# A decoder kernel's first loads reordered, and its feed-forward weight rounded later

## The chip, the cores and the metric

The kernel runs on one core of a Trainium2 chip. A core has five engines that run their own instruction streams and meet only at semaphores: TensorE (PE, matrix products and transposes), VectorE (DVE), ScalarE (ACT), GpSimd (POOL) and SyncE (SP, which here issues transfers). The metric is the device time of one execution in microseconds (us); less is better.

## The reference, cut to what matters

Two decoder layers run over x of 8 x 256 x 512 fp32 (8 sequences, called batches here). What the change touches is the first layer and the weight of its feed-forward part:

```python
x = x + attention(layernorm(x), W_qkv, W_o)        # 16 heads, causal, with a bias by distance
x = x + time_mixing(layernorm(x), ctx)             # a scan along the 256 positions
x = x + ffn(layernorm(x), weight)                  # below
...                                                # second layer: banded attention, cross attention, experts

def quant_dequant(flat):                           # blocks of 128 values
    s = max(abs(block)) / 448.0
    return fp8_e4m3(block / s) * s
def ffn(x, weight):
    return quant_dequant(x) @ quant_dequant(weight).T
```

So the 512 x 512 weight has to be rounded block by block (scale, round to 4 significant bits, scale back) and turned, before the first product of the feed-forward part. The two projections of the cross attention are rounded to int8 and turned likewise.

## The kernel before, in words

The program is written by hand, engine by engine, with explicit semaphores; what stands in an engine's list runs in that order. The order of DVE within a batch comes from a small list of slots: `order` (L962) puts extra work behind a step's maximum, from the tables `parts` (L969 to L978) and `PREP_AT` (L960).

**Loads.** SP issues all first transfers on one queue (L2554 to L2566): the constants, the feed-forward weight (`raw_f`, 1024 KB), batch 0 of x (512 KB), the attention's weights `Wqkv0` (3072 KB), two small vectors, the other seven batches of x (3584 KB, semaphore `s_x`), the output weights `Wo0` (1024 KB), the two int8 weights, bias rows and the first context tile.

**Head of the program.** DVE first runs `dve_prep` (L1895): two casts, then all of the rounding of `raw_f` (`through_fp8`, L1098: a maximum over blocks, two small operations, and six operations over 2048 values a partition). PE waits for it in `pe_prep` (L1935), turns the 16 blocks (L1930), and ACT copies the four full PSUM banks to `Wf` (L1957). Behind that, DVE takes batch 0's layer norm: `ln_stats` (L526) on DVE, three Newton passes for the inverse root on POOL (`ln_newton`, L538), `ln_apply` (L550) on DVE. PE then turns the normalised x (L685) as the first instruction of `pe_attention`, behind the waits for `Wqkv0`.

**Stage 1, attention and time mixing.** A batch is eight steps of one unit (four heads by 128 queries) each. In step i PE makes the scores of unit i, DVE their maximum (L894), ACT the exponentials (L843), PE turns the probabilities two steps later (L715) and multiplies them by the values three steps later (L755). Between them stand the projections of the same or the next batch, written to three PSUM banks. Each bank is given to its uses in the order of the plan (L509 to L517), and PE waits for `free[bank]` before it writes one again. In steps 1 to 5 of batch 0, bank 2 goes to the keys' last block, then `v` 0 (step 2), `v` 1 (step 3), the turned x of batch 1 (`x` 0, step 4), and its first query block (`q` 0, step 5). The two `v` are copied out by DVE (L953), the query block by DVE (L947), the turned x by ACT (L862). DVE also runs the layer norm of batch 1 in steps 1 (`stats`, L922, behind a wait for `s_x`) and 3 (`norm`), and the int8 rounding of the other two weights in steps 5 to 7 and in batch 1. The time mixing of a batch runs one to two batches behind its attention.

**From stage 1 to stage 2.** When the last batch of x is done, all engines pass `stage_over`. PE turns the int8 weights (`pe_prep_int8`) into four PSUM banks in turn, and ACT copies them out (`act_prep_int8`: L1955 four times, L1957 four times, one row copy L1965). In the same time DVE and POOL begin the feed-forward stage (`dve_linear`, L1977): norm, block steps, then ACT scales the blocks (L2026), DVE rounds them, ACT scales back (L2039), PE turns and multiplies by `Wf`. ACT reaches L2026 of the first batch only behind its weight copies. SP meanwhile loads the second layer's weights; `Wkv` is the second of them.

Of the kernel before, what the change touches and what calls it, by code (L numbers as in the profile page):

```python
# [17 lines left out]
U32 = mybir.dt.uint32  # L18
ALU = mybir.AluOpType
# [343 lines left out]
def decoder(nc, x_in, ctx_t, w_qkv0, w_o0, decay, first, w_ffn, w_qkv1, w_p1, b_p1, w_q, b_q, w_kv,  # L363
            b_k, b_v, w_p, b_p, w_gate, w0, w1, wo, consts_in, out):
    rows_dram = nc.dram_tensor("sorted_rows", (SLOT_TILES * P, ROW), F32).ap()
    with ExitStack() as ctx:
# [61 lines left out]
        KH0 = area(W, 18432, KT_D, 4 * T).rearrange("p j (h k) -> p j h k", k=T)  # L428
# [450 lines left out]
        def dve_attention(dve, ch, st):  # L879
# [34 lines left out]
            def work(kind, n, b):  # L914
# [10 lines left out]
                if kind == "prep":  # L925
                    return dve_prep_int8(dve, ch, n // 3, n % 3)
# [33 lines left out]
            PREP_AT = {(0, 5): [0], (0, 6): [1], (0, 7): [2], (1, 1): [3], (1, 2): [4], (1, 3): [5]}  # L960
# [27 lines left out]
            ch.fresh()  # L988
            if st.causal:
                dve_wkv_start(dve, ch)  # L990
            ln_stats(dve, ch, st, 0)
            normalise_x(0)
# [104 lines left out]

        def through_fp8(dve, ch, src, tmp, top, inverse, n):  # L1098

            ch.done(fp8_steps(dve, ch, src, top, inverse))  # L1100
            ch.done(dve.tensor_tensor(src, src, over_block(inverse, n), ALU.mult))
            ch.done(fp8_round(dve, ch, src, tmp))
            return dve.tensor_tensor(src, src, over_block(top, n), ALU.mult)

# [777 lines left out]
        raw_f, raw_q, raw_p = (area(W, 10240 + 2048 * i, KT_D, D) for i in range(3))  # L1882
# [12 lines left out]
        def dve_prep(dve, ch):  # L1895
# [3 lines left out]
            dve.wait_ge(prep_loaded[0], 16)  # L1899
            through_fp8(dve, ch, raw_f.rearrange("p a (b c) -> p (a b) c", c=P), prep_tmp, blockmax, blockinv,  # L1900
                        16).then_inc(prep_ready[0], 1)
# [33 lines left out]
        def pe_prep(pe):  # L1935
            pe.wait_ge(s_consts, 16)
            pe.wait_ge(ident_ready, 1)
            pe_turn_weights(pe, 0, raw_f, ident, 0)
            pe.wait_ge(prep_free, KT_D)

        def pe_prep_int8(pe):
# [19 lines left out]
        def act_prep_int8(act):  # L1961
# [591 lines left out]
        def _(sp):  # L2553
            sp.dma_start(cst[:, :], consts_in).then_inc(s_consts, 16)  # L2554
            sp.dma_start(raw_f, w_ffn).then_inc(prep_loaded[0], 16)
            sp.dma_start(X[:, 0:TT, :], x_in[:, 0:TT, :]).then_inc(s_x0, 16)
            sp.dma_start(Wqkv0, w_qkv0).then_inc(s_w, 16)
            for dst, src in ((NEG_EXP, decay), (FIRST, first)):
                sp.dma_start(col[:, dst:dst + 4], src).then_inc(s_small, 16)
            sp.dma_start(X[:, TT:NT, :], x_in[:, TT:NT, :]).then_inc(s_x, 16)  # L2560
            sp.dma_start(Wo0, w_o0).then_inc(s_wo, 16)
# [11 lines left out]
            for dst, src in ((Wqkv1, w_qkv1), (Wkv, w_kv)):  # L2573
                sp.dma_start(dst, src).then_inc(s_w2, 16)
# [47 lines left out]
        def _(act):  # L2622
            ch = Chain(act, c_act)
            act_take_weights(act, Wf, 0)
# [108 lines left out]
```

## Time and profile before

| | |
|---|---|
| median of 3 runs | 2505.57 us (2504.89 to 2507.59) |
| the profiled execution | 2508.92 us |
| its span in the trace | 2506.8 us |
| PE busy | 2196.1 us, 88% of the span |
| DVE busy | 1754.1 us, 70% |
| ACT busy | 1202.0 us, 48% |
| POOL busy | 666.8 us, 27% |

The span runs from the first to the last recorded instruction; 2.1 us of the execution lie outside it. Busy shares are means over stages of different kinds: the head of the program (up to 32 us) and the change from stage 1 to stage 2 (around 631 us) are short stretches in which PE hardly works, and the shares say nothing of them. They are read from the timeline.

### The profile page before, as it was taken

The page shows a single profiled execution, that of the slowest core. Times are in us where ns is not written, and L with a number is a line of the kernel's source. Part 1 is how long each engine was busy: PE and PEld are TensorE (multiplying, and loading weights), DVE is VectorE, ACT ScalarE, POOL GpSimd, SP SyncE. Part 2 cuts the span into 40 slices and gives each one's busy share as a digit, 9 for nine tenths or more (in the row PEclk, how much of TensorE's full clock was granted, in tenths as well). Part 3 has the DMA queues.
Part 4 walks back from the last instruction along what each step waited for, and adds up shares of the span by engine and source line. Part 5 has one row for each costly group of instructions (what it writes and reads, how often), then busy time and mean ns, then how long its engine had stood idle before and what let it go on. Part 6 is the DMA issues. An engine that isn't in the chain of part 4 may idle for free.

```text
span 2506.8 us, 35603 instructions
## 1 busy us (share of the span) xinstructions
PE 2196.1 (88%) x11480; PEld 1695.8 (68%) x11480; DVE 1754.1 (70%) x2731; ACT 1202.0 (48%) x2230; POOL 666.8 (27%) x876
## 2 busy tenths in 40 slices
PE   5999999992668999999579999974499999999997
PEld 3666666651326778887348878864388888888885
DVE  3467777778763666666455767434399999999996
ACT  2444444440534333433223343311388888888884
POOL 1022111112431101000121211013335555545453
PEclk9999999985789999999789999755699999999998
DMA  5000000000600000000053333134313331333110
GB/s 215 1 1 9 8 8 8 8 9 9 265 1 13 13 14 16 12 13 19 13 106 81 86 81 89 23 159 165 103 42 131 145 137 65 121 143 126 53 42 8
DMA packets 85461, 160.60 MB, mean 64 GB/s; under 512 B 39482, under 2 KB 64314, under 8 KB 81152
## 3 DMA queue, kind: packets, MB, share of 16 engines
q1 hardware_dynamic: 68448, 113.75, 14.6%
q0 software_dynamic: 11312, 35.55, 3.9%
q10 hardware_dynamic: 5616, 10.23, 1.4%
q8 instruction: 47, 0.77, 0.1%
q14 instruction: 38, 0.31, 0.0%
HBM read 98.51 MB, written 33.18 MB: 53 GB/s over the span
## 4 chain that ended last, share of the span: by engine, by line
PE 75%; DVE 11%; POOL 5%; issue 4%; ACT 3%; DMA 1%; SPq 1%; DVEq 0%; ACTq 0%; POOLq 0%; PEldq 0%
PE ps L679 22%; PE ps L2377 8%; PE ps L2379 8%; PE ps L2378 8%; PE ps L1129 4%; PE ps L1448 3%; PE ps L755 3%; PE ps L729 3%; PE ps L1151 2%; PE ps L1460 1%; DVE small L1684 1%; PE ps L715 1%; PE ps L2372 1%; PE ps L685 1%; POOL sorted_rows L2237 1%
## 5 line engine op out<-in xcount | busy, mean ns | idle before, releaser
L2491 DVE TENSOR_TENSOR ring<-W,ring 128x1024 fp32r<-128x1024 f32 x390 | 467.2, 1244 | 30.6 <-ACT ring_last L2451 19.1
L2451 ACT CAST ring<-W 128x1024 fp32r x390 | 397.6, 1052 | 124.5 <-PE ps L2379 114.4
L679 PE MATMUL ps<-scr,W 128*128 128x256 f32 (+1 forms) x1408 | 335.3, 382 | 9.9 <-DVEq L1746 4.1
L679 PEld LDWEIGHTS ps<-scr,W 128*128 128x128 f32 (+1 forms) x1408 | 249.5, 187 | 45.7 <-DVEq L1746 6.0
L679 PE MATMUL ps<-W,scr 128*128 128x512 f32 x512 | 241.4, 615 | 5.1 <-DVEq L1746 2.1
L2377 PE MATMUL ps<-ring,rows_turned 128*128 128x512 f32 x546 | 217.2, 398 | 6.4 <-DVE ring L2491 6.4
L542 POOL TENSOR_TENSOR small<-small 128x2 f32<-128x2 f32 x144 | 40.0, 278 | 680.1 <-DVE small L535 672.6
L2379 PE MATMUL ps<-ring,rows_turned 128*128 128x512 f32 x546 | 214.5, 393 | 0.0
L2378 PE MATMUL ps<-ring,rows_turned 128*128 128x512 f32 x546 | 214.3, 392 | 0.0
L2535 POOL TENSOR_SCALAR scr<-scr,cst 128x512 f32<-128x512 f32 x38 | 134.5, 3540 | 201.5 <-ACT scr L2434 201.4
L679 PEld LDWEIGHTS ps<-W,scr 128*128 128x128 f32 x512 | 95.8, 196 | 105.7 <-issue 96.2
L843 ACT ACTIVATE scr<-ps,small 128x128 f32<-128x128 f32 (+1 forms) x256 | 104.1, 419 | 122.1 <-DVE small L894 122.0
L1225 ACT COPY scr<-ps 128x512 f32<-128x512 f32 x64 | 37.4, 585 | 219.8 <-PE ps L1140 219.8
L1129 PEld LDWEIGHTS ps<-scr,W 128*128 128x128 f32 x1024 | 122.6, 192 | 3.3
L2377 PEld LDWEIGHTS ps<-ring,rows_turned 128*128 128x128 f32 x546 | 103.4, 189 | 27.7 <-issue 7.0
L1448 PE MATMUL ps<-W 128*128 128x33 f32 x768 | 121.5, 292 | 0.0
L1129 PE MATMUL ps<-scr,W 128*128 128x48 f32 x1024 | 120.4, 271 | 0.0
L2379 PEld LDWEIGHTS ps<-ring,rows_turned 128*128 128x128 f32 x546 | 103.2, 189 | 21.8
L2378 PEld LDWEIGHTS ps<-ring,rows_turned 128*128 128x128 f32 x546 | 103.5, 190 | 20.7
L1239 ACT ACTIVATE W<-ps,cst 128x256 f32<-128x256 f32 x256 | 96.7, 492 | 38.5 <-PE ps L679 38.5
L1448 PEld LDWEIGHTS ps<-W 128*128 128x128 f32 x768 | 114.3, 217 | 0.9 <-ACT W L1619 0.3
L2537 POOL TENSOR_TENSOR cst<-cst,scr 128x512 f32<-128x512 f32 x38 | 107.0, 2817 | 10.7 <-DMA cst<-out_x,cst 7.9
(295 smaller groups left out, 4698.5 us busy)
## 6 DMA issues: line engine op xcount, KB each, us to landing
W<-in_w SPq DMA_DIRECT2D x16, 2048.0 KB, 11.9
W<-in_wo SPq DMA_DIRECT2D x8, 2048.0 KB, 17.4
sorted_rows<-scr POOLq DMA_DIRECT2D x1, 10062.0 KB, 44.3
rowb<-sorted_rows ACTq DMA_DIRECT2D x39, 256.0 KB, 2.7
query_rows<-q_high SPq DMA_DIRECT2D x64, 128.0 KB, 3.0
key_rows<-k_high SPq DMA_DIRECT2D x64, 128.0 KB, 3.2
W<-in_w_qkv SPq DMA_DIRECT2D x2, 3072.0 KB, 12.9
W<-in_ctx_t SPq DMA_DIRECT2D x8, 512.0 KB, 3.6
```

Source lines behind the costliest of these rows:

```text
L679: last = pe.matmul(o, w(k), x(k), start=(k == 0), stop=(k == KT_D - 1))
L843: last = act.activation(PR[:, u % 2, h, 0:nk], scores_at(st, u)[:, h // 2, h % 2, :], ACT.Exp, bias=negmax[:, u % 2, h:h + 1], accum_out=r ...
L1129: last = pe.matmul(o[:, b * WIDE:(b + 1) * WIDE], QBD[:, g * NBLK + b, :, :].rearrange("p h q -> p (h q)"), bKT[:, j, BLK * b:BLK * b + WI ...
L1239: last = act.activation(QBD[:, (2 * n + h // 4) * NBLK:(2 * n + h // 4 + 1) * NBLK, h % 4, :], o[:, 0:T].rearrange("p (b q) -> p b q", b=N ...
L1448: last = pe.matmul(ps[:, 6 + j // 2, c:c + DH0 + 1], cPT[:, k, 4 * j + h, t * P:(t + 1) * P], cV[par][k][:, 4 * j + h, :], start=(k == 0), ...
L2377: pe.matmul(o, x[0], w[0], start=start, stop=False)
L2378: pe.matmul(o, x[1], w[0], start=False, stop=False)
L2379: return pe.matmul(o, x[0], w[1], start=False, stop=stop)
L2451: act.copy(ring[slot][:, 0, :], chunk_of_weights(off[c >= UPS], c)).then_inc(ex["chunk_high"], 1)
L2491: dve.tensor_tensor(ring[slot][:, 1, :], chunk_of_weights(off[c >= UPS], c), ring[slot][:, 0, :].bitcast(F32), ALU.subtract).then_inc(ex[" ...
L2535: ch.done(pool.tensor_scalar(YS, YS, gate_of[:, i:i + 1], None, ALU.mult))
L2537: ch.done(pool.tensor_tensor(XR, XR, YS, ALU.add))
```

## The change

The loads are issued in another order: constants, batch 0 of x, `Wqkv0`, the two vectors, `Wo0`, then `raw_f`, then the rest of x. The rounding of `raw_f` is cut in four pieces, which DVE runs in steps 1 to 4 of batch 0, in the slot behind the step's maximum. The 16 transposes of PE and the four copies of ACT for `Wf` go behind stage 1, ahead of those for the int8 weights. `raw_f` lies elsewhere in the buffer `W`, so that it survives stage 1; `KH0` (the keys of stage 1) makes room, and `Wkv`, which is loaded over `raw_f`, now waits until PE has turned it. DVE multiplies the decay column by -1 (L582) behind batch 0's norm instead of ahead of it.

```diff
-        KH0 = area(W, 18432, KT_D, 4 * T).rearrange("p j (h k) -> p j h k", k=T)
+        KH0 = area(W, 20480, KT_D, 4 * T).rearrange("p j (h k) -> p j h k", k=T)
...
-            PREP_AT = {(0, 5): [0], (0, 6): [1], (0, 7): [2], (1, 1): [3], (1, 2): [4], (1, 3): [5]}
+            PREP_AT = {(0, 1): [6], (0, 2): [7], (0, 3): [8], (0, 4): [9], (0, 5): [0], (0, 6): [1], (0, 7): [2], (1, 1): [3], (1, 2): [4], (1, 3): [5]}
...
             ch.fresh()
+            ln_stats(dve, ch, st, 0)
+            normalise_x(0)
             if st.causal:
                 dve_wkv_start(dve, ch)
-            ln_stats(dve, ch, st, 0)
-            normalise_x(0)
...
-        raw_f, raw_q, raw_p = (area(W, 10240 + 2048 * i, KT_D, D) for i in range(3))
+        raw_f, raw_q, raw_p = (area(W, at, KT_D, D) for at in (17420, 12288, 14336))
...
-            dve.wait_ge(prep_loaded[0], 16)
-            through_fp8(dve, ch, raw_f.rearrange("p a (b c) -> p (a b) c", c=P), prep_tmp, blockmax, blockinv,
-                        16).then_inc(prep_ready[0], 1)
+
+        def dve_prep_fp8(dve, ch, part):
+
+            src, bits = raw_f.rearrange("p a (b c) -> p (a b) c", c=P), prep_tmp
+            if part == 0:
+                dve.wait_ge(prep_loaded[0], 16)
+                ch.done(fp8_steps(dve, ch, src, blockmax, blockinv))
+                ch.done(dve.tensor_tensor(src, src, over_block(blockinv, 16), ALU.mult))
+            elif part == 1:
+                ch.done(dve.tensor_scalar(bits.bitcast(U32), src.bitcast(U32), 0x7F800000, None, ALU.bitwise_and))
+                ch.done(dve.tensor_scalar(bits, bits, 2.0 ** -6, 1.5 * 2.0 ** 20, ALU.max, ALU.mult))
+            elif part == 2:
+                ch.done(dve.tensor_tensor(src, src, bits, ALU.add))
+                ch.done(dve.tensor_tensor(src, src, bits, ALU.subtract))
+            else:
+                dve.tensor_tensor(src, src, over_block(blockmax, 16), ALU.mult).then_inc(prep_ready[0], 1)
...
         def pe_prep(pe):
             pe.wait_ge(s_consts, 16)
             pe.wait_ge(ident_ready, 1)
+
+        def pe_prep_weights(pe):
             pe_turn_weights(pe, 0, raw_f, ident, 0)
-            pe.wait_ge(prep_free, KT_D)
-
-        def pe_prep_int8(pe):
             pe_turn_weights(pe, 1, int_q, ident_b, KT_D)
...
-        def act_prep_int8(act):
+        def act_prep_weights(act):
+            act_take_weights(act, Wf, 0)
             act_take_weights(act, WqI, KT_D)
...
             sp.dma_start(cst[:, :], consts_in).then_inc(s_consts, 16)
-            sp.dma_start(raw_f, w_ffn).then_inc(prep_loaded[0], 16)
             sp.dma_start(X[:, 0:TT, :], x_in[:, 0:TT, :]).then_inc(s_x0, 16)
             sp.dma_start(Wqkv0, w_qkv0).then_inc(s_w, 16)
...
+            sp.dma_start(Wo0, w_o0).then_inc(s_wo, 16)
+            sp.dma_start(raw_f, w_ffn).then_inc(prep_loaded[0], 16)
             sp.dma_start(X[:, TT:NT, :], x_in[:, TT:NT, :]).then_inc(s_x, 16)
-            sp.dma_start(Wo0, w_o0).then_inc(s_wo, 16)
...
-            for dst, src in ((Wqkv1, w_qkv1), (Wkv, w_kv)):
-                sp.dma_start(dst, src).then_inc(s_w2, 16)
+            sp.dma_start(Wqkv1, w_qkv1).then_inc(s_w2, 16)
+            sp.wait_ge(prep_full, KT_D)
+            sp.dma_start(Wkv, w_kv).then_inc(s_w2, 16)
...
         def _(act):
             ch = Chain(act, c_act)
-            act_take_weights(act, Wf, 0)
             act.wait_ge(s_small, 16 * 2)
```

On DVE, from the head of the program to batch 0's first query block, the order before is this (L1085 to L1103 are the rounding, L529 the statistics of batch 0, L553 its norm):

```order
L1085 TENSOR_REDUCE small<-W 128x16
L1086 TENSOR_SCALAR small<-small 128x16
L1087 RECIPROCAL small<-small 128x16
L1101 TENSOR_TENSOR W<-W,small 128x2048
L1093 TENSOR_SCALAR scr<-W 128x2048
L1094 TENSOR_SCALAR scr<-scr 128x2048
L1095 TENSOR_TENSOR W<-W,scr 128x2048
L1096 TENSOR_TENSOR W<-W,scr 128x2048
L1103 TENSOR_TENSOR W<-W,small 128x2048
```

These nine instructions stood ahead of everything of batch 0; they are gone from there.

On DVE in steps 1 to 5 of batch 0 the order now is this (L894 is a step's maximum, L953 copies a `v` out, L553 is batch 1's norm, L947 the query block; the line numbers are those of the changed file):

```order
L535 TENSOR_SCALAR small<-small 128x2
L1085 TENSOR_REDUCE small<-W 128x16
L1086 TENSOR_SCALAR small<-small 128x16
L1087 RECIPROCAL small<-small 128x16
L1898 TENSOR_TENSOR W<-W,small 128x2048
L894 TENSOR_REDUCE small<-ps 128x4
L1900 TENSOR_SCALAR scr<-W 128x2048
L1901 TENSOR_SCALAR scr<-scr 128x2048
L953 COPY scr<-ps 128x512
L894 TENSOR_REDUCE small<-ps 128x4
L553 TENSOR_SCALAR scr<-X,small 128x512 x2
L1903 TENSOR_TENSOR W<-W,scr 128x2048
```

Before, L535, the two maxima, the copy L953 and the norm stood there with nothing between them; the second half of piece three, the second `v`, the maximum of step 4 and the last piece follow in the same manner.

On ACT, at the change from stage 1 to stage 2, the difference is this (L1955 and L1957 are now L1959 and L1961, L1965 is L1970, L2026 is L2031):

```order
-L1955 COPY W<-ps 128x4x4x32 x4
-L1957 COPY W<-ps 128x512 x4
-L1965 COPY rowb<-ps 128x512
-L2026 ACTIVATE scr<-scr,small 128x128 x8
...
+L1961 COPY W<-ps 128x512 x4
+L1959 COPY W<-ps 128x4x4x32 x4
+L1961 COPY W<-ps 128x512 x4
+L1970 COPY rowb<-ps 128x512
+L2031 ACTIVATE scr<-scr,small 128x128 x8
```

Four copies from PSUM now stand ahead of the others, and so ahead of the first scaling of the feed-forward stage.

## Rows read from the trace of the kernel before

**Rows 1.** The page's fourth part: the chain that ended last, by engine.
```profile
PE 75%; DVE 11%; POOL 5%; issue 4%; ACT 3%; DMA 1%; SPq 1%; DVEq 0%; ACTq 0%; POOLq 0%; PEldq 0%
```

**Rows 2.** Timeline at the head: start, duration, instruction, [idle before, releaser]; DMA issues: us to landing.
```profile
2.11 0.57 SPq L2557 DMA_DIRECT2D W<-in_w_qkv  x1
3.74 0.44 SPq L2560 DMA_DIRECT2D X<-in_x  x1
...
W<-in_w_qkv SPq DMA_DIRECT2D x1, 3072.0 KB, 14.0
X<-in_x SPq DMA_DIRECT2D x1, 3584.0 KB, 21.3
...
6.98 2.29 DVE L1085 TENSOR_REDUCE small<-W 128x16 f32<-128x2048 f32 x1 [2.05 <-DMA W<-in_w_ffn]
```

**Rows 3.** Timeline at the head, DVE: the rounding, and batch 0's statistics.
```profile
12.12 1.23 DVE L1093 TENSOR_SCALAR scr<-W 128x2048 uint32<-128x2048 uint32 x1
14.64 2.29 DVE L1095 TENSOR_TENSOR W<-W,scr 128x2048 f32<-128x2048 f32 x1
19.30 2.29 DVE L1103 TENSOR_TENSOR W<-W,small 128x2048 f32<-128x2048 f32 x1
26.35 1.28 DVE L529 BATCH_NORM_STATS2 small<-X 128x6 f32<-128x512 f32 x2
```

**Rows 4.** PE's first work: timeline, and windows (stretch, length, PE busy, matmuls, clock, DMA).
```profile
21.74 3.65 PE L1930 MATMUL ps<-cst,W 128*128 128x128 f32 x16 [21.74 <-DVE W L1103]
32.36 1.94 PE L685 MATMUL ps<-cst,scr 128*128 128x128 f32 x8 [6.97 <-DVE scr L553]
...
34.98:38.38 3.40, 3.40 (x9) 1.00 0.04 17
38.38:41.90 3.52, 3.51 (x17) 1.00 0.00 0
```

**Rows 5.** Timeline of batch 0, steps 1 to 5: DVE and PE.
```profile
55.48 0.17 DVE L535 TENSOR_SCALAR small<-small 128x2 int32<-128x2 int32 x1
56.75 0.69 DVE L894 TENSOR_REDUCE small<-ps 128x4 f32<-128x512 f32 x1 [1.10 <-PE ps L733]
60.45 0.69 DVE L953 COPY scr<-ps 128x512 f32<-128x512 f32 x1 [3.01 <-PE ps L679]
62.20 3.60 PE L679 MATMUL ps<-W,scr 128*128 128x512 f32 x8
66.91 0.60 PE L685 MATMUL ps<-cst,scr 128*128 128x128 f32 x4
70.34 1.22 DVE L894 TENSOR_REDUCE small<-ps 128x4 f32<-128x1024 f32 x1 [3.82 <-PE ps L733]
73.79 0.42 DVE L947 TENSOR_SCALAR scr<-ps 128x256 f32<-128x256 f32 x1 [2.23 <-PE ps L679]
```

**Rows 6.** Timeline: ACT's last `Wf` copy at the head; then the change of stages.
```profile
25.42 0.59 ACT L1957 COPY W<-ps 128x512 f32<-128x512 f32 x1 [0.27 <-PE ps L1930]
...
631.66 1.89 PE L1930 MATMUL ps<-scr 128*128 128x128 bf16 x16 [0.94 <-DVEq L938]
632.37 4.70 ACT L1955 COPY W<-ps 128x512 bf16<-128x512 bf16 x4 [26.42 <-PE ps L1930]
639.72 0.59 ACT L1965 COPY rowb<-ps 128x512 f32<-128x512 f32 x1 [0.77 <-PE ps L1947]
641.33 2.44 ACT L2026 ACTIVATE scr<-scr,small 128x128 f32<-128x128 f32 x8 [1.02 <-DVE small L1087]
649.22 1.00 DVE L553 TENSOR_SCALAR scr<-X,small 128x512 f32<-128x512 f32 x2 [1.47 <-POOL small L545]
```

**Rows 7.** PE in the feed-forward stage, behind a gap: timeline, and windows as above.
```profile
676.78 8.55 PE L2055 MATMUL ps<-W,scr 128*128 128x512 f32 x16 [2.73 <-DVE X L1996]
698.33 7.11 PE L2055 MATMUL ps<-W,scr 128*128 128x512 f32 x16 [2.72 <-DVE X L1996]
...
676.78:685.16 8.38, 8.38 (x16) 0.83 0.00 0
```

More of the change, by code:

```diff
@@ L925, in work @@
                 if kind == "prep":
-                    return dve_prep_int8(dve, ch, n // 3, n % 3)
+                    return dve_prep_int8(dve, ch, n // 3, n % 3) if n < 6 else dve_prep_fp8(dve, ch, n - 6)
                 if kind in WKV_STEPS:
@@ L1096, in fp8_round @@
             return dve.tensor_tensor(src, src, tmp, ALU.subtract)
[L1098 to L1103, printed above, removed]
         def pe_banded(pe):
@@ L2628, in _ @@
             stage_over(act, 1)
-            act_prep_int8(act)
+            act_prep_weights(act)
             act_linear(act)
@@ L2667, in _ @@
             stage_over(pe, 1)
-            pe_prep_int8(pe)
+            pe_prep_weights(pe)
             pe_linear(pe)
```

## The prediction

> **What bounds the kernel now.** First the chain by engine: TensorE (PE) carries 75% of it [rows 1], so a change on another engine counts only where PE waits for it. Then the timeline at the two places where PE hardly works.
>
> At the head PE begins the attention at 32.36 us, behind an idle gap that VectorE (DVE) ends [rows 4]. Followed backwards: DVE starts batch 0's statistics at 26.35, because it spent 6.98 to 21.59 on rounding the feed-forward weight (19.30 + 2.29), and then had to wait for ScalarE (ACT), whose last copy of the turned weight ends at 26.01 and which stands ahead of the exponential of the decay column [rows 3, 6]. The attention's own weights had been there since 2.11 + 14.0 = 16.11 [rows 2]. So 16 us of the head go to a weight that is first multiplied by in the feed-forward stage, behind 631.66.
>
> At the change of stages the last sum of x releases PE at 631.66, ACT copies weights until 640.31, idles 1.02, and scales the first blocks at 641.33; DVE's norm of the second batch, at 649.22, had waited 1.47 for GpSimd [rows 6]. These two idle times are all the cover there is for more copies.
>
> **The head: what goes.** PE's start now needs `Wqkv0` and batch 0's norm. The rest of x lands at 3.74 + 21.3 = 25.04, 8.93 us behind `Wqkv0`, for 3584 KB: 401 KB a us [rows 2]. Without 1024 KB (2.55 us) of feed-forward weight ahead of it, `Wqkv0` lands at 16.11 - 2.55 = 13.6. Batch 0 of x lands at 6.98 - 2.55 + 512/401 = 5.7. From there the statistics, the Newton passes and the norm need what they needed before, 32.36 - 26.35 = 6.0, plus three small DVE operations that I put at under 1 us (an estimate from the 0.17 of a small one in [rows 5]; at most they took 26.35 - 21.59 = 4.8, which would put PE's start at 16.5). That is 12.7, so `Wqkv0` is the later, by about one microsecond. The decay column's exponential comes behind that load too, but DVE now asks for it only behind the norm. PE starts at 13.7: gain 32.36 - 13.7 = 18.7. Bounds: 32.36 - 16.5 = 15.9 with the small operations at their most, or 16.2 if the order of issue did not move the landing at all; no more than 19.1, since even at a rate one tenth higher 4200 KB do not land before 13.3.
>
> The 16 early transposes do not have to be replaced as a warm-up: PE idled 6.97 behind them, and its first projections ran slowly nevertheless (9 matmuls in 3.40 us, then 17 in 3.52, though the clock row shows 1.00 in both) [rows 4]. The slow start moves with the work; I cost it at nothing.
>
> **The head: what could now be late.** The rest of x has two 1024 KB transfers ahead of it instead of one: 25.04 + 2.55 = 27.6. DVE waits for it ahead of the statistics of batch 1, which ended at 55.65 and take about 2 us: needed at 53.7 - 18.7 = 35. Seven microseconds to spare. The feed-forward weight lands ahead of it, and is asked for after it. Both are free; if the cover went, DVE's whole queue would stand, the maxima with it, and PE behind them.
>
> **Batch 0: what comes in.** DVE's rounding is cut where its rows begin: A 12.12 - 6.98 = 5.14, B 14.64 - 12.12 = 2.52, C 19.30 - 14.64 = 4.66, D 2.29 us; together 14.61 [rows 2, 3]. They are not all hidden, since `v` 0, `v` 1, the turned x of batch 1 and its first query block share one bank, and DVE empties it of both `v`. I walk through it in the old times [rows 5]:
> - A starts at 55.48 + 0.17 = 55.65, ends 60.79. The maximum of step 2 (0.69) waits for it: 61.5 instead of 57.4. ACT's exponentials come 4 us late, but PE wants them only two steps on.
> - B until 64.0; the copy of `v` 0 (0.69) until 64.7, where it had begun at 60.45. PE needs the bank for `v` 1, which had started at 62.20: PE stalls 2.5 us.
> - Maximum of step 3 (0.69), norm of batch 1 (1.00, the duration of the same line in [rows 6]), C: 64.7 + 0.69 + 1.00 + 4.66 = 71.1. The copy of `v` 1 until 71.8. PE needs the bank for the turned x, which had started at 66.91 and now would at 69.4: it stalls again, to a sum of 71.8 - 66.9 = 4.9.
> - The maximum of step 4 is now ready from PE at 70.34 + 4.9, ends at 76.5; D until 78.8. The first query block is ready from PE at 73.79 + 4.9 = 78.7: no stall.
>
> So the price is 4.9, and it stays, since PE had no gap in these steps to make it up. Bounds: 0 (every piece hidden, if banks come free otherwise than I read) and 14.6 (nothing hidden). I take the walk, as each of its times has a row. GpSimd's Newton passes for batch 1 run beside A; twelve of them with statistics and norm fit into the head's 6.0 us, and now nearly 10 lie between statistics and norm, so they are free unless A and B block GpSimd almost throughout.
>
> **The change of stages: what comes in.** PE turns 16 fp32 blocks and ACT makes four copies ahead of the int8 ones. At the head the same work took 26.01 - 21.74 = 4.27 from PE's first transpose to ACT's last copy [rows 4, 6]. Before, ACT got its first bank 632.37 - 631.66 = 0.71 after PE's start. So ACT's chain moves by 4.27 - 0.71 = 3.6. Of that 1.02 goes into ACT's idle time: the first scaling is 2.5 late. DVE's rounding behind it is as late, and of that 1.47 goes into its wait for GpSimd, whose passes do not depend on ACT: 1.1 us remain. Bounds: 0 and 4.3 (no cover). Less than nothing is excluded, since work is only added to that chain. `Wkv` and the 32 small transfers queued behind its new wait on SyncE start some 4 us later; PE asks for them when the feed-forward stage is over, behind the sums of eight batches, of which rows 7 show two 21 us apart. The cover is tens of microseconds; without it PE would wait up to 4 us.
>
> **Sum.** -18.7 + 4.9 + 1.1 = -12.7. The profiled execution took 2508.92, with a span of 2506.8; the change would make these 2496.2 and 2494.1. The median of the runs is 3.35 us below the profiled one, so it comes to 2505.57 - 12.7 = 2492.9. The forecast's own range, with the lower bound on the gain and one microsecond on each other term, is 2491 to 2497.
>
> **Rivals.**
> 1. DVE's rounding hides entirely. For it: rows 5 show DVE waiting 3.01 and 3.82 for PE. Against: these waits are shorter than A and C. It gives 2492.9 - 4.9 = 2488.0.
> 2. The rounding is exposed whole, moved and not hidden: 2492.9 + (14.6 - 4.9) = 2502.6, no change that can be told. For it: A and C both end behind the instruction that PE waits for. Against: PE has 3.6 us of `v` 1 and more of the scores to run meanwhile.
> 3. Each stall in batch 0 costs a fall of PE's clock as well. Of two gaps of 2.73 and 2.72 in the feed-forward stage, one was followed by 16 matmuls in 8.55 with a granted clock of 0.83, a mean between the levels of 2.4 and 1.2 GHz; the other by the same in 7.11 [rows 7]. A fall costs 1.4, two of them 2.9: 2495.8. The Trainium skill (TensorE: Matmul & The Clock Gate, section "HAM oscillation — how this bites in real kernels") says that idle time between groups of matmuls sets the array back to its lower rate, which is paid again each time. By that rule the sum would be this rival's, by the second gap of the rows the forecast's; the trace agrees in one case of two.
> 4. The lower level holds on through batch 0: slower. There the head's rows give 3.40/9 against 3.52/17 us a matmul, a factor of 1.8. From `v` 1 at 62.20 to the query block at 73.79 are two steps, 5.8 each; five steps at 1.8 are 0.8 x 29 = 23 us more: 2516. It makes the kernel slower from 12.7/0.8 = 16 us of PE work at the low level on. Against: at the head PE left its slow pace after 3.4 us of unbroken work.
>
> **Chances.** Forecast 0.62; rival 1 0.12; rival 2 0.09; rival 3 0.14; rival 4 0.03. By 0.2%, 5 us, a measurement of this kernel can tell a change from none, so faster means below 2500.6: the forecast, rivals 1 and 3, and a little of what lies between these and rival 2, 0.89. Same 0.08, slower 0.03. The range takes in rivals 1 and 3 and reaches towards rival 2: 2487 to 2499.
>
> **What would show it.** In the profile after: PE's first instruction is the turn of x, at 13.7; if it is at 16, the loads did not move. The `v` 1 projection starts at 46.0 (64.7 - 18.7) with an idle gap of about 2.5, released by DVE's copy, and the turn of batch 1's x at 53.1 behind a second one of similar length; without gaps rival 1 holds, with gaps of 5 and more rival 2. Windows over the `v` 1 projection and the steps behind it show the clock: 1.00 for the forecast, less for rivals 3 and 4. The last sum of x releases PE at 631.66 - 13.8 = 617.9. ACT's first scaling is 12.2 behind that instead of 9.7, and the second batch's norm 18.7 instead of 17.6. Later stages keep their lengths. If one is longer or shorter by over 1 us, the sum was made over too few places.

## The result: 10.6 us less, and where they came from

The changed kernel took 2495.59 us (median of 8 runs, 2490.04 to 2501.64) against 2506.17 us of the kernel before on the same chip: a ratio of 0.9957, 95% interval 0.9946 to 0.9968, or 8.0 to 13.5 us less. Timed again later beside the kernel before it took 2493.11 against 2506.31, a ratio of 0.9948 (0.9935 to 0.9961). The prediction, 2492.9 or 12.7 us less, lies in both intervals.

The profiled execution took 2494.51 us with a span of 2492.5 us, 14.3 us below the span before. The page's first part tells of no such change. PE is as busy as before, and the chain that ended last is 75% PE again, as in [rows 1].

```profile
PE 2196.6 (88%) x11480; PEld 1693.8 (68%) x11480; DVE 1752.5 (70%) x2731; ACT 1202.7 (48%) x2230; POOL 676.0 (27%) x876
```

**The head.** Timeline of the changed kernel (start, duration, instruction, [idle before, releaser]), with the landing of the attention's weights (KB, us from issue) at its place:

```profile
1.64 0.43 SPq L2561 DMA_DIRECT2D W<-in_w_qkv  x1
W<-in_w_qkv SPq DMA_DIRECT2D x1, 3072.0 KB, 12.3
...
11.68 1.00 DVE L553 TENSOR_SCALAR scr<-X,small 128x512 f32<-128x512 f32 x2 [3.35 <-POOL small L545]
14.13 1.94 PE L685 MATMUL ps<-cst,scr 128*128 128x128 f32 x8 [14.13 <-DMA W<-in_w_qkv]
15.22 0.20 ACT L2631 ACTIVATE col<-col 128x4 f32<-128x4 f32 x1 [13.21 <-DMA col<-in_first]
16.75 7.04 PE L679 MATMUL ps<-scr,W 128*128 128x256 f32 x24 [0.68 <-ACT scr L862]
24.30 5.57 PE L679 MATMUL ps<-scr,W 128*128 128x256 f32 x24 [0.52 <-DVE scr L947]
```

`Wqkv0` lands at 1.64 + 12.3 = 13.94, and releases PE at 14.13 instead of 32.36 [rows 4]: a gain of 18.23. Batch 0's norm is done at 12.68, 1.26 ahead of the weights. ACT copies the turned x from 15.33 on, behind the exponential of the decay column, which had waited for a small vector queued behind the weights. PE's projections of batch 0 come in groups; the first 24 begin at 16.75, and the second 24, a landmark in what follows, at 24.30.

**Batch 0.** Timeline of DVE and PE in steps 1 to 4, then windows over PE's second `v` (stretch, length, PE busy, matmuls, granted clock, DMA share, GB/s):

```profile
37.47 2.28 DVE L1085 TENSOR_REDUCE small<-W 128x16 f32<-128x2048 f32 x1
40.28 2.29 DVE L1898 TENSOR_TENSOR W<-W,small 128x2048 f32<-128x2048 f32 x1
45.72 0.69 DVE L953 COPY scr<-ps 128x512 f32<-128x512 f32 x1
47.84 2.29 DVE L1903 TENSOR_TENSOR W<-W,scr 128x2048 f32<-128x2048 f32 x1
50.16 2.29 DVE L1904 TENSOR_TENSOR W<-W,scr 128x2048 f32<-128x2048 f32 x1
52.48 0.69 DVE L953 COPY scr<-ps 128x512 f32<-128x512 f32 x1
...
46.47 5.40 PE L679 MATMUL ps<-W,scr 128*128 128x512 f32 x8 [2.20 <-DVE scr L953]
53.23 0.66 PE L685 MATMUL ps<-cst,scr 128*128 128x128 f32 x4
...
46.47:48.00 1.53, 1.53 (x3) 0.78 0.00 0
48.00:50.00 2.00, 2.00 (x3) 0.50 0.00 0
```

Both stalls that the prediction's walk through batch 0 forecast are here, both released by DVE's copy of a `v`. The first shows as 2.20 ahead of the second `v`. That projection took 5.40 instead of 3.60 [rows 5], with the clock at 1.2 GHz (0.50), and hardly a gap is left ahead of the turn of batch 1's x. In the second profile of the same kernel the clock stayed up, and the second stall shows as a gap:

```profile
24.98 5.56 PE L679 MATMUL ps<-scr,W 128*128 128x256 f32 x24 [0.52 <-DVE scr L947]
...
47.13 3.70 PE L679 MATMUL ps<-W,scr 128*128 128x512 f32 x8 [2.20 <-DVE scr L953]
...
53.89 0.66 PE L685 MATMUL ps<-cst,scr 128*128 128x128 f32 x4 [1.77 <-DVE scr L953]
```

The price of batch 0, by which it takes longer than before, is the same, since the turn waits for DVE's copy either way: from the second 24 projections to the turn are 53.23 - 24.30 = 28.93 in the one trace and 53.89 - 24.98 = 28.91 in the other, where the kernel before took 66.91 - 42.41 = 24.50 (its row is shown below). That is 4.4.

**The change of stages.** Timeline of PE, ACT and DVE, to be read beside [rows 6]:

```profile
619.15 3.68 PE L1935 MATMUL ps<-cst,W 128*128 128x128 f32 x16 [0.94 <-DVEq L938]
...
623.35 4.71 ACT L1959 COPY W<-ps 128x512 bf16<-128x512 bf16 x4
631.20 2.44 ACT L2031 ACTIVATE scr<-scr,small 128x128 f32<-128x128 f32 x8
637.53 1.00 DVE L553 TENSOR_SCALAR scr<-X,small 128x512 f32<-128x512 f32 x2
640.26 2.45 ACT L2031 ACTIVATE scr<-scr,small 128x128 f32<-128x128 f32 x8 [0.16 <-DVE small L1087]
```

ACT has no idle time left ahead of its first scaling, and the wait for GpSimd ahead of the second batch's norm is gone. Both covers are spent.

**The whole, by landmarks.** SP's load of the second context tile (L2570 before, L2575 now) stands some batches behind the head, so its distance to the second 24 projections carries the whole price of batch 0. The kernel before, then the changed one:

```profile
42.41 5.56 PE L679 MATMUL ps<-scr,W 128*128 128x256 f32 x24 [0.52 <-DVE scr L947]
...
227.30 0.35 SPq L2570 DMA_DIRECT2D W<-in_ctx_t  x1
```

```profile
213.68 0.35 SPq L2575 DMA_DIRECT2D W<-in_ctx_t  x1
```

Each kernel was profiled twice, and each stretch is read from the same rows of the four timelines. "Start" is PE's first turn of x, "stage end" is SP's load of the second layer's weights, "banded" GpSimd's clearing of a buffer at that stage's start, "gate" the load of the gate's weight:

| stretch, us | before | again | changed | again |
|---|---|---|---|---|
| to the start | 32.36 | 32.15 | 14.13 | 14.01 |
| start to second 24 projections | 10.05 | 10.33 | 10.17 | 10.97 |
| these to the second context load | 184.89 | 184.90 | 189.38 | 189.35 |
| context load to stage end | 404.33 | 406.66 | 405.45 | 406.42 |
| stage end to the second scaling | 20.32 | 20.31 | 21.13 | 21.14 |
| second scaling to banded | 90.77 | 89.08 | 89.13 | 89.07 |
| banded to gate | 924.25 | 923.32 | 923.32 | 918.48 |
| gate to the end | 839.83 | 837.95 | 839.79 | 838.16 |

Rows one, three and five repeat to 0.2 us in these pairs and carry the change: -18.2, +4.5 and +0.8. The others differ as much between two profiles of one kernel as between the two kernels. For the second profiles it had been expected that the 2.20 gap returns, that `v` 1 then takes 5.4 or 3.6 without a change in the lead (by how much the second context load comes earlier than in the kernel before), and that the later stages differ. This came; only the stage end of the kernel before, 634.04, lay outside the 631 to 633 named for it.

### The profile page after: what moved, and what is told of

The parts are those of the page before. It is cut to its first block, busy times and chain, and to the rows that moved or that the text cites. A ratio compares the mean times of both kernels' runs of the same rounds, so it can differ in the third digit from the quotient of the medians.

```text
span 2492.5 us, 35607 instructions
## 1 busy us (share of the span) xinstructions
PE 2196.6 (88%) x11480; PEld 1693.8 (68%) x11480; DVE 1752.5 (70%) x2731; ACT 1202.7 (48%) x2230; POOL 676.0 (27%) x876
## 4 chain that ended last, share of the span: by engine, by line
PE 75%; DVE 11%; POOL 4%; issue 4%; ACT 3%; DMA 2%; SPq 1%; DVEq 0%; ACTq 0%; POOLq 0%; PEldq 0%
PE ps L679 22%; PE ps L2382 8%; PE ps L2384 8%; PE ps L2383 8%; PE ps L1121 4%; PE ps L1440 3%; PE ps L755 3%; PE ps L729 3%; PE ps L1143 2%; PE ps L715 1%; PE ps L1452 1%; DVE small L1676 1%; PE ps L2377 1%; PE ps L685 1%; POOL sorted_rows L2242 1%
## 5 line engine op out<-in xcount | busy, mean ns | idle before, releaser
L2384 PEld LDWEIGHTS ps<-ring,rows_turned 128*128 128x128 f32 x546 | 103.2, 189 | 21.7
```

Source lines behind the costliest of these rows:

```text
L2384: return pe.matmul(o, x[0], w[1], start=False, stop=stop)
```

## The experiments

**The old order of loads, all else as changed.** 

```diff
+            sp.dma_start(raw_f, w_ffn).then_inc(prep_loaded[0], 16)
             sp.dma_start(X[:, 0:TT, :], x_in[:, 0:TT, :]).then_inc(s_x0, 16)
...
             sp.dma_start(X[:, TT:NT, :], x_in[:, TT:NT, :]).then_inc(s_x, 16)
+            sp.dma_start(Wo0, w_o0).then_inc(s_wo, 16)
```

> The changed kernel with the loads issued in the order of the kernel before (feed-forward weight second, output weights behind the rest of x); all else as changed. Theory (the head is bound by the landing of the attention's weights): PE's first turn of x waits for that landing and starts at 16.2 to 16.6 us instead of 14.13; batches 2 to 5 run 2.1 to 2.5 us less early than in the changed kernel, 11.1 to 11.5 us ahead of the kernel before instead of 13.6. Rival (the head is bound by the statistics, Newton passes and norm, and the loads are free): start and lead as in the changed kernel.

Measured: PE starts at 16.09, just ahead of the expected 16.2; the second context load is at 215.95, a lead of 11.35; the time of the one execution is 2493.59. Against the profiled execution of the changed kernel the order of the loads is worth 16.09 - 14.13 = 2.0 us of the 18.2. The landing varies, though: in the seven traces of this study that load `Wqkv0` whole and ahead of the feed-forward weight, PE starts between 13.31 and 14.13, 13.8 in the mean, so 2.0 to 2.8 is what can be said. The other 16.3 come from taking the rounding, and the turns and copies behind it, out of the head. Batch 0's stretch is 189.37, a price of 4.5 as with the new order: the feed-forward weight is not late in either.

**Without the rounding.**

```diff
-                ch.done(fp8_steps(dve, ch, src, blockmax, blockinv))
...
-                dve.tensor_tensor(src, src, over_block(blockmax, 16), ALU.mult).then_inc(prep_ready[0], 1)
+                dve.sem_inc(prep_ready[0], 1)
```

This kernel turns the weight unrounded, so it computes its feed-forward part with another weight.

> The changed kernel with all nine rounding operations of the feed-forward weight left out (it is turned unrounded, so the feed-forward part is computed with another weight). Theory (what batch 0 loses, it loses to these operations in DVE's queue): no gap of PE ahead of the second v, which runs in 3.6 us and not in 5.4, and batches 2 to 5 are 18.1 us ahead of the kernel before, the whole lead that PE has at its first instruction, against 13.6 in the changed kernel. Rival (batch 0 loses because it now runs beside the loads that are still landing until 33 us, or because the early transposes no longer warm PE): a loss of 1 us or more stays, lead 17 or less.

Measured: 184.92 from the second 24 projections to the context load, 0.03 more than before, a lead of 18.06 as expected, and 2481.2 us in one execution. All of the 4.5 of batch 0 is the rounding. That keys and weight lie elsewhere, that loads still land and that the early turns are gone costs nothing there. Of the 13.1 us by which its span is below that of the changed kernel's profiled execution, 4.4 are there at the context load and 8.1 arise behind the start of the banded stage, where equal code scatters (next section).

**Without the third piece.**

```diff
             elif part == 2:
-                ch.done(dve.tensor_tensor(src, src, bits, ALU.add))
-                ch.done(dve.tensor_tensor(src, src, bits, ALU.subtract))
+                pass
```

Here too the weight stays unrounded.

> The changed kernel without the two operations of piece C (add and subtract of the rounding constant; the weight stays unrounded). Theory (PE's gap of 2.2 us ahead of the second v is made by A and B, the projection behind it then runs at the lower clock, 5.4 instead of 3.6 us, and C lies beside that slow projection): the gap and the slow projection stay, only some 0.3 us come back, lead 13.8 to 14.2. Rival 1 (the walk of the prediction: the clock does not matter, C makes a second gap of its own): lead 13.6 + 2.0 = 15.6 or more. Rival 2 (the slow projection is C's doing, by contention for SBUF): the projection takes 3.6 us again, lead 15.6 or more as well, told from rival 1 by the projection's duration.

Measured: the clock stayed at 2.4 GHz in `v` 1, which took 3.70, and the copy of it came as soon as it was done (timeline, PE and DVE):

```profile
47.09 3.70 PE L679 MATMUL ps<-W,scr 128*128 128x512 f32 x8 [2.20 <-DVE scr L953]
...
50.83 0.69 DVE L953 COPY scr<-ps 128x512 f32<-128x512 f32 x1 [2.28 <-PE ps L679]
```

The price of batch 0 fell from 4.5 to 187.37 - 184.89 = 2.5. So pieces A and B cost 2.5 and piece C another 2.0, as the walk had it. The lead, 15.0, lies between the 13.8 to 14.2 of the theory and the 15.6 of its rivals, as the head of this trace was 0.6 slower (second 24 projections at 24.93). The reading that the slow `v` 1 is what costs, and piece C is hidden beside it, fell: with C left in, the second profile of the changed kernel has a `v` 1 at full clock and the whole price of 4.45. By the same profile C does not make `v` 1 slow either. This kernel's time, 2496.18 in one execution, is above the 2494.51 of the changed kernel's profiled execution, although it was 1.4 us ahead of it at the context load; from single times a difference of that size cannot be read.

**Seven pieces that fit DVE's waits.** The same nine operations, of which the first three stay one piece, are spread by the room in front of each copy.

```diff
+            PREP_FIRST = {(0, 5): [12]}
+            PREP_LAST = {(0, 3): [9, 10]}
-            PREP_AT = {(0, 1): [6], (0, 2): [7], (0, 3): [8], (0, 4): [9], (0, 5): [0], ...
+            PREP_AT = {(0, 1): [6], (0, 2): [7], (0, 3): [8], (0, 4): [11], (0, 5): [0], ...
...
```

> The changed kernel with the same nine operations in seven pieces in other slots: maximum, scale and inverse behind the maximum of step 1, the first product behind that of step 2, the masking behind the norm in step 3, scaling of the mask and the addition behind the copy of the second v in step 3, the subtraction behind the maximum of step 4, the last product behind the copy of the first query block in step 5. Theory (only what stands ahead of the copies of both v costs): by the times of the trace before, the copy of the first v ends at 62.2, just when PE wants the bank, all others are in time; no gap over 0.3 us, the second v in 3.6 us at clock 1.00, lead 17.6 to 18.1 us. Rival (14.6 us more of DVE in five steps cannot be hidden, it is put off): PE stalls later in steps 4 to 7, lead 13 to 16.

Measured: 185.30, a price of 0.4 instead of 4.5, and 2488.24 us against 2506.67, one execution of each; the lead is 17.68, as expected. DVE copies `v` 0 ahead of PE's need, and `v` 1 follows without a gap:

```profile
43.20 0.69 DVE L953 COPY scr<-ps 128x512 f32<-128x512 f32 x1
...
44.11 3.60 PE L679 MATMUL ps<-W,scr 128*128 128x512 f32 x8
```

So in these steps the total of DVE's work is not what costs; where it is cut and placed is.

**The same, with the attention's weights in three loads.** PE waits for the part that it multiplies by, ahead of its first query, key and value projection.

```diff
-            sp.dma_start(Wqkv0, w_qkv0).then_inc(s_w, 16)
+            for part in range(3):
+                sp.dma_start(Wqkv0[:, :, part * D:(part + 1) * D], w_qkv0[:, :, part * D:(part + 1) * D]).then_inc(s_wp[part], 16)
```

> The kernel with the finer slots of e4_slots, and the attention's weights loaded as three transfers (queries, keys, values, 1024 KB each), for each of which PE waits only at the first projection that uses it. Theory (with the weights out of the way the head is bound by batch 0's norm): PE's first turn at 12.6 to 12.8 us instead of 13.3 to 14.1, the first projection right behind it; lead in batches 2 to 5 18.3 to 19.4 us over the kernel before (13.6 in the changed kernel); median 2487 to 2491, ratio to the kernel before 0.9925 to 0.994. Rival (loads by column pieces land more slowly, or PE's slow start eats what it gains): first turn as before or lead no better than e4_slots, 17.7.

Measured: 2490.02 us (median of 6), ratio 0.9940 (0.9923 to 0.9958); the context load is at 209.36, against 209.62 without the split. The lead is 17.9, below the 18.3 to 19.4 expected, though PE starts at 12.63 as forecast. It then waits for ACT:

```profile
12.63 1.94 PE L686 MATMUL ps<-cst,scr 128*128 128x128 f32 x8 [12.63 <-DVE scr L554]
16.62 6.89 PE L680 MATMUL ps<-scr,W 128*128 128x256 f32 x24 [2.05 <-ACT scr L865]
...
15.40 0.20 ACT L2643 ACTIVATE col<-col 128x4 f32<-128x4 f32 x1 [13.39 <-DMA col<-in_first]
```

ACT's copies stand behind the exponential, and its vector behind the weights. The wait for the weights had covered this one.

**That vector first.**

```diff
             sp.dma_start(X[:, 0:TT, :], x_in[:, 0:TT, :]).then_inc(s_x0, 16)
+            for dst, src in ((NEG_EXP, decay), (FIRST, first)):
+                sp.dma_start(col[:, dst:dst + 4], src).then_inc(s_small, 16)
             for part in range(3):
...
-            for dst, src in ((NEG_EXP, decay), (FIRST, first)):
-                sp.dma_start(col[:, dst:dst + 4], src).then_inc(s_small, 16)
```

> The kernel of e5 (finer pieces, weights in three parts), with the loads of the two small vectors moved from behind the attention's weights to ahead of them, right behind batch 0's x. In e5 TensorE turned x at 12.63 but got its first projection only at 16.62, because ScalarE's copies of the turned x stand behind the exponential of the decay column, which began at 15.40, when the vector had landed behind the weights. Theory: that queue is the whole reason why e5 gained only 0.1 to 0.3 us over e4. Then ScalarE's exponential is done long before 12.6, the first projection starts at 12.63 + 1.94 + 0.68 = 15.3, the second 24 at 22.7 instead of 24.02, and the lead over the kernel before at the second batch's context load grows from 17.9 to 19.2 us. Rival: TensorE's slow start takes it back (it lasts by the time and not by the work), the second 24 begin at 23.5 or later and the lead stays below 18.5. Second rival: the two loads cost 2.2 us of issue on SyncE ahead of the weights, so the weights' first part lands later and the first projection waits for it, at 16 or later.

Measured: 2488.58 us (median of 6, 2482.88 to 2498.35), ratio 0.9925 (0.9904 to 0.9947).

```profile
12.32 1.94 PE L686 MATMUL ps<-cst,scr 128*128 128x128 f32 x8 [12.32 <-DVE scr L554]
14.94 8.30 PE L680 MATMUL ps<-scr,W 128*128 128x256 f32 x24 [0.68 <-ACT scr L865]
23.75 5.57 PE L680 MATMUL ps<-scr,W 128*128 128x256 f32 x24 [0.52 <-DVE scr L950]
```

The wait for ACT is down to the 0.68 that the kernel before has too, and the loads are not late: the theory's cause was right. Its gain was not: the first 24 projections took 8.30 where they had taken 6.89, the second 24 began at 23.75 and not at 22.7, and the context load at 209.11 leads by 18.2. That is the first rival: PE's slow start took the gain back in this trace. How far it always does, one trace cannot tell, as the first 24 take from 6.92 to 7.91 in the nine other traces that have neither a warm-up nor the longer wait for ACT.

**A warm-up ahead of it.** On top of the last kernel, PE turns the identity 32 times while it waits for x.

```diff
             pe.wait_ge(s_consts, 16)
             pe.wait_ge(ident_ready, 1)
+            for n in range(32):
+                pe.transpose(ps[:, WORK + causal.bank("x", 0), (n % 4) * P:(n % 4 + 1) * P], ident, ident)
```

> The kernel of e7, with 32 turns of the identity ahead of TensorE's first turn of x, from the landing of the constants (about 4.7) to about 12, into the bank that the turned x overwrites. In the kernel before 16 turns of the weight stood there, 6.97 us ahead of the turn of x. Theory A (the prediction, which cost the missing warm-up at nothing): the slow start moves with the work, from the turn of x to the second 24 projections it is 10.0 to 11.0 us as in all runs so far, and the time is that of e7. Theory B: TensorE's slow start is spent by any unbroken work, so the first 24 projections take 5.6 us instead of 7 to 7.9, the second 24 begin 1.5 to 2.3 us earlier than in e7, and the lead at the second batch's context load grows by as much.

Measured: 2488.44 us (median of 6, 2485.08 to 2491.62), ratio 0.9929 (0.9913 to 0.9944). Timeline of PE, then one window in the warm-up and one over the turn of x:

```profile
5.25 6.57 PE L1955 MATMUL ps<-cst 128*128 128x128 f32 x32 [5.25 <-DVE scr L1898]
12.44 1.06 PE L686 MATMUL ps<-cst,scr 128*128 128x128 f32 x8 [0.61 <-DVE scr L554]
14.29 5.45 PE L680 MATMUL ps<-scr,W 128*128 128x256 f32 x24 [0.79 <-ACT scr L865]
20.25 5.57 PE L680 MATMUL ps<-scr,W 128*128 128x256 f32 x24 [0.52 <-DVE scr L950]
...
6.00:8.00 2.00, 2.00 (x11) 1.00 1.00 379
12.00:14.00 2.00, 1.06 (x8) 1.00 1.12 415
```

Theory B: the turn of x took 1.06 instead of 1.94, the first 24 projections 5.45 instead of 8.30, and the second 24 began 3.5 us earlier, more than the 1.5 to 2.3 expected. Part of this is the trace that it is set against: from PE's turn of x to the second 24 are 7.8 here, 11.4 there and 10.05 to 11.0 in the other traces without a warm-up (that with the longer wait for ACT left out), so the warm-up is worth 2.2 to 3.6. The context load, at 205.59, leads the kernel before by 21.7, 3.5 more than without the warm-up. In the median of the time these 3.5 do not show; the two kernels' intervals overlap, and the six times of the kernel without it reach over 15 us. Whether later stages take the 3.5 back or only hide them in their scatter stays open.

**The warm-up alone, in the changed kernel.** 42 turns of the identity, all else as changed.

> The changed kernel with one addition: 42 turns of the identity ahead of TensorE's first turn of x, from 5.25 to about 13.9 (at 0.205 us each, as the 32 of e8 took), into the bank that the turned x overwrites. The loads are as in the changed kernel, so the attention's weights still release the turn of x at about 14.0. Theory B of e8 (the slow start is spent by any unbroken work): the first 24 projections take 5.45 us instead of 7.04, ScalarE's copies come as early as there, and the second 24 begin at 14.0 + 7.8 = 21.8 instead of 24.30 to 24.98; the lead over the kernel before at the second batch's context load is 15.5 to 16.5 us instead of 13.0 to 13.6, and the time about 2.5 us below that of the changed kernel. Rival: what e8 gained came from the loads in three parts and the earlier start and not from the turns; then the second 24 begin at 24 or later here.

Measured: 2490.94 us (median of 6), ratio 0.9934 (0.9918 to 0.9949). Timeline and windows of PE:

```profile
5.17 6.59 PE L1944 MATMUL ps<-cst 128*128 128x128 f32 x42 [5.17 <-DVE scr L1890]
13.32 1.09 PE L685 MATMUL ps<-cst,scr 128*128 128x128 f32 x8 [1.56 <-DMA W<-in_w_qkv]
15.21 7.13 PE L679 MATMUL ps<-scr,W 128*128 128x256 f32 x24 [0.79 <-ACT scr L862]
22.86 5.57 PE L679 MATMUL ps<-scr,W 128*128 128x256 f32 x24 [0.52 <-DVE scr L947]
...
15.00:17.00 2.00, 1.79 (x5) 0.68 1.01 414
17.00:19.00 2.00, 2.00 (x6) 0.50 1.13 481
```

Neither expectation holds as a whole. The turn of x ran fast, 1.09, so the turns of the identity do what the earlier start might have done. But they ended sooner than reckoned (the 42 took 6.59, where the 32 had taken 6.57), 1.56 us of idle time lay ahead of the turn and 0.79 behind it, and the clock fell to 1.2 GHz (0.50) during the first projections: 7.13, about as long as without a warm-up. From start to second 24 projections are 9.5, between the 7.8 of the warmed and the 10.05 to 11.4 of the other kernels; the lead at the context load (212.25) is 15.05.

**The set of turns and copies at the change of stages, twice.**

```diff
             pe_turn_weights(pe, 0, raw_f, ident, 0)
-            pe_turn_weights(pe, 1, int_q, ident_b, KT_D)
+            pe_turn_weights(pe, 0, raw_f, ident, KT_D)
+            pe_turn_weights(pe, 1, int_q, ident_b, 2 * KT_D)
```

> The changed kernel with the turn of the feed-forward weight done twice at the change of stages: 16 more transposes and four more copies by ACT, at the same place. Theory (ACT's copies stand ahead of the first scaling, and the first set has used up the cover of ACT's and DVE's idle time): the first scaling comes 12.07 + 3.4 = 15.5 us behind the end of stage 1 (9.70 in the kernel before, 12.07 in the changed one), the second batch's scaling 21.13 + 3.4 = 24.5 (20.32, 21.13). Rival (the copies are hidden beside DVE's and GpSimd's work): the second scaling stays within 0.5 us of 21.13.

Measured: 2496.06 us. ACT's chain:

```profile
635.34 2.44 ACT L2033 ACTIVATE scr<-scr,small 128x128 f32<-128x128 f32 x8
644.39 2.44 ACT L2033 ACTIVATE scr<-scr,small 128x128 f32<-128x128 f32 x8 [0.16 <-DVE small L1087]
```

The stage ended at 620.76. Against the second profile of the changed kernel the second set moved the first scaling by 14.58 - 12.08 = 2.50 and the second by 23.63 - 21.14 = 2.49. That is less than the 3.4 expected for a set, but nothing of it is hidden; the first set had moved the second scaling by 0.8 only. The cover was 1.02 on ACT and 1.47 on DVE [rows 6], and the first set used it up.

## Why the prediction held, and where it missed

| term, us | predicted | profiled | profiled again |
|---|---|---|---|
| head, to PE's start | -18.7 | -18.2 | -18.1 |
| slow start of PE | 0 | +0.1 | +0.6 |
| batch 0 | +4.9 | +4.5 | +4.5 |
| change of stages | +1.1 | +0.8 | +0.8 |
| sum | -12.7 | -12.8 | -12.2 |

- **Head.** The bound was named rightly: `Wqkv0`, by about one microsecond over the norm (1.26). It landed at 13.94 instead of 13.6, and PE started at 14.13 instead of 13.7; over the seven traces with this order of loads it starts at 13.8 in the mean. The 2.55 taken off for the weight ahead of it lies within the 2.0 to 2.8 of the experiment with the old loads.
- **Luck at the head.** The prediction let only DVE wait for the decay column's exponential. ACT's copies of the turned x stand behind it too, and its vector landed at 15.23 (2.63 + 12.6). ACT's first copy began 1.20 behind PE's turn of x, against 1.18 before, so the wait that was not looked at cost next to nothing; with PE 1.5 earlier it showed as 2.05 in place of 0.68.
- **Loads that could be late.** The rest of x landed at 28.8 (4.18 + 24.6) where 27.6 was forecast, and DVE took its statistics at 35.59: the cover held.
- **Slow start.** "The slow start moves with the work" held: 10.2 and 11.0 now against 10.1 and 10.3 before, although the 16 early turns are gone. Over the seven traces of the study in which PE's start waits for `Wqkv0` without a warm-up it is 10.2 to 11.0, 10.7 in the mean, so half a microsecond may belong to the missing turns; two traces of the kernel before are too few to tell. The kernels with a warm-up show why they had been of little help: they ended at 25.39, 6.97 ahead of the turn of x [rows 4], and that turn took the 1.94 of a cold start, where it takes 1.06 behind a warm-up that ends 0.61 ahead.
- **Batch 0.** Both stalls came at the named instructions. `v` 1 was forecast at 46.0 and began at 46.47; the turn of batch 1's x at 53.1 and began at 53.23. Without piece C one stall remained, at 2.5, as walked. The walk was 0.4 too dear, mostly because it added up the durations of DVE's short operations, which in the trace follow one another more closely: from the copy of `v` 0 to piece C are 47.84 - 45.72 = 2.12, where the walk has 0.69 + 0.69 + 1.00 = 2.38. Rival 1 (hidden) and rival 2 (whole) fell.
- **Clock.** The forecast held 1.00 over `v` 1. In the profile it was 0.50, so the fall that rival 3 speaks of came once, and took 5.40 - 3.70 = 1.7 us where the rival had 1.4. Its price did not come: the turn of x waits for DVE's piece C, and the slow projection lies beside that. Rival 4's lower level did not hold on: the clock is 1.00 again from 51 us. The Trainium skill (TensorE: Matmul & The Clock Gate, section "HAM oscillation — how this bites in real kernels") tells of a kernel in which waits of about 3 to 5 us between groups of matmuls set the array back each time. The waits here are shorter than those, and the trace agrees only in part. Of the 6 traces that have this 2.20 gap, 3 show a fall: the first profile of the changed kernel, the one with the old loads and the one with the warm-up alone have a `v` 1 of 5.40; the second profile, the one without piece C and the one with the doubled turns have one of 3.70.
- **GpSimd beside DVE.** The Newton passes stayed off the path, although one operation was held for 2.22 us (below).
- **Change of stages.** The mechanism was right, ACT's idle time and DVE's wait as the only cover; the first scaling is 12.07 behind the stage's end (12.2 forecast), the second batch's norm 18.40 (18.7 forecast). The stage's end itself was forecast at 617.9 and came at 619.1, and at 620.8 in the second profile: that is the next point.
- **"Later stages keep their lengths" is the step that failed.** They do not keep them between two profiles of one kernel: 4.84 us between banded and gate for the changed one, 2.33 from context load to stage end for the one before. By the prediction's own test, over 1 us, the sum would have been made over too few places; as unchanged kernels fail it against themselves, the test was too sharp. Two of the experiments' kernels, whose code there is the same, show it best (banded and gate of the one with the vectors first, then of the warm-up alone):

```profile
728.69 6.92 POOL L1375 MEMSET W<- 128x8192 f32 x1
1656.82 0.34 SPq L2603 DMA_DIRECT2D scr<-in_w_gate  x1
```

```profile
728.61 6.92 POOL L1367 MEMSET W<- 128x8192 f32 x1
1645.37 0.33 SPq L2593 DMA_DIRECT2D scr<-in_w_gate  x1
```

928.1 us against 916.8. Nearly all of it is PE taking longer over the same work: in these two stretches PE is busy 838.10 and 827.45 us with the same 5025 recorded matmuls, at a mean granted clock of 0.92 and 0.93. In the two profiles of the changed kernel it is 835.19 and 829.69 for 5040 matmuls, a difference of 5.50 beside the 4.84 of the stretch. So the scatter goes with the clock, which spends more time at its lower level in one execution than in another; what decides that was not taken apart. It makes up 4.84 of the 4.9 us between the two profiled spans of the changed kernel, and is large enough for the measured 10.6 and 13.2 to differ from the 12.7 and from each other; that it is the reason there is argued, not shown.

The kernels that keep the change and mend what it left (finer pieces, then the weights in three parts, the small vectors ahead of them, and a warm-up) took 2488.24 (one execution), 2490.02, 2488.58 and 2488.44 us. Their times do not tell them apart.

## What to carry to other kernels

Work that is moved into an engine's idle time has to be cut by the room in front of each instruction that another engine waits for: four pieces cost 4.5 us, the same work in seven pieces at other places 0.4. Before a load is split or moved, follow each engine's list to the next wait; behind the one that is removed stands another (here a 2 KB vector), and behind that PE's slow start. If PE has time to spare ahead of its first work, let it do something that ends just as the real work can begin: turns that ended 0.6 us ahead saved 2.2 to 3.6 us at the head, turns that ended 7 us ahead about half a microsecond, if anything, and those that ended 1.6 us ahead lost a good part of their gain to a fall of the clock. In the time of the whole kernel the gain of the warm-up did not show.

## What the runs showed of the hardware that was not expected

- **The granted clock does not show the slow start.** Its rows read 1.00 from the first instruction on, yet the same eight turns of x take 1.94 cold and 1.06 warm, and 24 projections 8.30 and 5.45. In later stretches the row does show it: 0.50 where `v` 1 took 5.40.
- **Equal gaps, unequal falls.** The 2.20 gap ahead of `v` 1 was followed by a fall in three traces and by none in three; gaps of 1.56 and 0.79 were followed by one behind a warm-up.
- **GpSimd held by DVE.** Of twelve small operations of one size on GpSimd, eleven took 0.2 us and one 2.22; it began 0.12 behind DVE's L1898, an operation with two inputs from SBUF, and ended with it. In the five other traces with these pieces the same operation took 2.22 as well. Beside L1085, with one input, they took 0.20:

```profile
39.57 0.20 POOL L545 TENSOR_TENSOR small<-small 128x2 f32<-128x2 f32 x1
40.40 2.22 POOL L544 TENSOR_SCALAR small<-small 128x2 f32<-128x2 f32 x1
```

The Trainium skill (SBUF — State Buffer, section "🔬 SBUF: two separate sides") says that such a DVE operation and a GpSimd operation that reads SBUF lock each other out for a whole instruction; the trace agrees, with 40.40 + 2.22 = 42.62 beside 40.28 + 2.29 = 42.57.
